# Where matmul operands begin in SBUF: an adaLN attention and LoRA mixture kernel, with its buffers moved by up to 512 bytes

## The chip, the cores and the metric

The kernel runs on one core of a Trainium2 chip. The metric is the device time of one execution in microseconds (us), lower is better. All inputs, outputs and weights are float32.

## The reference

```python
h = layernorm(x) * (1 + ca) + sa                    # x is 4 x 1024 x 256; sa, ca, ... from silu(c) @ wmod
xn = layernorm(h) * gamma + beta
q, k, v = xn @ qkv[:, :256], xn @ qkv[:, 256:512], xn @ qkv[:, 512:]
x = x + ga * (softmax(causal(q @ k.T / 16)) @ v @ o_proj + h)
h = layernorm(x) * (1 + cb) + sb
gate, up = h @ Wg.T, h @ Wu.T                       # 256 -> 704
w = top-2 of softmax(h @ Wr.T) over 8 experts
y = (silu(gate) * up) @ Wd.T
for e in range(8):                                  # rank-16 adapters
    he = silu(gate + 2 * h @ Ag_e.T @ Bg_e.T) * (up + 2 * h @ Au_e.T @ Bu_e.T)
    y += 2 * w_e * (he @ Ad_e.T @ Bd_e.T)
out = x + gb * y
```

## The kernel before

Four batches of 1024 rows are worked through one after the other, each with an attention part (queries, scores, softmax, values) and a feed-forward part in two chunks of CH = 512 rows. Every engine has its own hand-written program, and semaphores tie the programs together, so the order of the instructions on each engine is fixed in the source.

Every large matmul is done in three. Each float32 operand is stored as two float32r tensors, a rounded `_hi` and the remainder `_lo`, and `product` multiplies hi by hi, lo by hi and hi by lo into the same PSUM bank:

```python
def mm(o, w, v, start, stop):
    return nc.tensor.matmul(o, w, v, start=start, stop=stop, skip_group_check=True)
def product(o, w, v, start, stop):
    mm(o, w[0], v[0], start, False)
    mm(o, w[0], v[1], False, False)
    return mm(o, w[1], v[0], False, stop)
```

In `mm`, `w` is the stationary operand: 128 columns of four bytes, 512 bytes in each partition, loaded into the array (the LDWEIGHTS of the profile). `v` is the moving operand, streamed through it: 512 columns (2,048 bytes in a partition) or 256 columns (1,024 bytes), fewer in a few places. While one matmul streams, the load for the next one runs. In the profile's rows the moving operand is the first name after the arrow, and the stationary one the second: `ps<-xT_hi,wgT_hi` streams `xT_hi` past a slice of `wgT_hi`.

The streams that matter, with the number of float32r matmuls of each in the whole kernel:

- 512 columns: `tm` past `bgT` and `buT` (576) and `ring` past `adT` (272), the adapters; `xT` past `wgT`, `wuT` (528) and `aT` (96), gate, up and adapter inputs; `xT` past `wqk` (96), the queries; `xT` past `qT` (144, and 48 each with 384, 256 and 128 columns), the scores.
- 256 columns: `vv` past `pT` (432), probabilities by values; `wdT` past `ring` (544), the down projection; `wvo` past `xT` (192), the values; `bdT` past `tm` (108), the last adapter product.

All slices of an operand that the matmuls take begin a multiple of 512 bytes after the buffer's start (`wr_both` of the router aside). So where an operand begins, modulo 512 bytes, is settled by its buffer's address, and that by the order in which the `sb(...)` lines declare the buffers, since each is put behind the one before it. Of an instruction this text calls **distance** the moving operand's first byte less the stationary operand's first byte, modulo 512.

Of the kernel before, what the change touches and what calls it, by code (L numbers as in the profile page):

```python
# [17 lines left out]
def adaln_attention_moe_lora(nc, x, qkv, o_proj, gamma, beta, Wg, Wu, Wd, Wr, Ag, Bg, Au, Bu, Ad, Bd, c, wmod, out):  # L18
    fp32 = mybir.dt.float32
    f32r = mybir.dt.float32r  # L20
# [7 lines left out]
    P = 128  # L28
    B, S, D = x.shape
    F = Wg.shape[1]  # L30
    E = Wr.shape[1]
    ER = Ag.shape[1]
    R = ER // E
    KT = D // P
    NT = S // P
# [3 lines left out]
    FT = -(-F // P)  # L39
# [14 lines left out]
    ctx = ExitStack()  # L54
    with ctx:
        def sb(name, shape, dt, where=ctx):
            return where.enter_context(nc.sbuf_tensor(name, shape, dt))

        def sem(name):
            return ctx.enter_context(nc.semaphore(name))  # L60


        wqk = [sb(f"wqk_{h}", [P, KT, D], f32r) for h in ("hi", "lo")]
        wvo = [sb(f"wvo_{h}", [P, KT, D], f32r) for h in ("hi", "lo")]
        wvo_full = sb("wvo_full", [P, KT, D], fp32)

# [2 lines left out]
        s_wr = sb("s_wr", [P, KT, E], fp32)  # L69

        WEIGHTS = {"wgT": [P, KT, FP], "wuT": [P, KT, FULL], "aT": [P, 2, KT, ER], "bgT": [P, FP], "buT": [P, FP],
                   "wdT": [P, FT, D], "adT": [P, FT, ER], "bdT": [P, D]}
        raw_ctx = ExitStack()
        with raw_ctx:
            raw = {n: sb(f"{n}_raw", shape, fp32, raw_ctx) for n, shape in WEIGHTS.items()}
        low = {n: sb(f"{n}_lo", shape, f32r) for n, shape in WEIGHTS.items()}
        high = {n: sb(f"{n}_hi", shape, f32r) for n, shape in WEIGHTS.items()}
        wgT, wuT, aT, bgT, buT, wdT, adT, bdT = [[high[n], low[n]] for n in WEIGHTS]
        ident = sb("ident", [P, P], fp32)
        identb = sb("identb", [P, P], bf16)  # L80
        causal = sb("causal", [P, P], bf16)
# [13 lines left out]
        xs = sb("xs", [P, NT, D], fp32)  # L95
        zb = sb("zb", [P, NT, D], fp32)
        xr = sb("xr", [P, NT, D], fp32)
        xT = [sb(f"xT_{h}", [P, 3, KT, CH], f32r) for h in ("hi", "lo")]
        tr_full = sb("tr_full", [P, 2, CH], fp32)
        t_split = [t[:, 1, :, :] for t in xT]  # L100
# [12 lines left out]
        nr_i = sb("nr_i", [P, NT], i32)  # L113
        neg_mean = sb("neg_mean", [P, NT], fp32)
        shift = sb("shift", [P, NT], fp32)
        rowmax = sb("rowmax", [P, NT], fp32)
        rowsum = sb("rowsum", [P, NT], fp32)
        rinv = sb("rinv", [P, NT], fp32)
        lg = sb("lg", [P, TC, E], fp32)
# [10 lines left out]
        at_ctx = ExitStack()  # L130
        with at_ctx:
            qT = [sb(f"qT_{h}", [P, KT, S], f32r, at_ctx) for h in ("hi", "lo")]
            spread_ctx = ExitStack()
            with spread_ctx:
                gate_spread = sb("gate_spread", [P, 2 * KT * B, P], fp32, spread_ctx)
            vv = [sb(f"vv_{h}", [P, NT, D], f32r, at_ctx) for h in ("hi", "lo")]
            stage_ctx = ExitStack()
            with stage_ctx:
                s_qkvT = sb("s_qkvT", [P, 3, KT, D], fp32, stage_ctx)
                s_o = sb("s_o", [P, KT, D], fp32, stage_ctx)  # L140
                s_mod = sb("s_mod", [P, KT, 6 * D], fp32, stage_ctx)
                s_scb = sb("s_scb", [P, KT, B, P], fp32, stage_ctx)
            pT = [sb(f"pT_{h}", [P, 2, NT, P], f32r, at_ctx) for h in ("hi", "lo")]
            probs = sb("probs", [P, 2, S], fp32, at_ctx)

# [4 lines left out]
        with mask_ctx:  # L150
# [2 lines left out]
            sb("pick_gap", [P, TC, ER], fp32, mask_ctx)  # L153
            pick_er = sb("pick_er", [P, 2, TC, ER], fp32, mask_ctx)
        ring = [sb(f"ring_{h}", [P, RING, CH], f32r) for h in ("hi", "lo")]
        tm = [sb(f"tm_{h}", [P, 4, CH], f32r) for h in ("hi", "lo")]
        act_s = sb("act_s", [P, 2, CH], fp32)
        hid = sb("hid", [P, HID, CH], fp32)
# [1493 lines left out]
```

## Time and profile before

| | |
|---|---|
| time, median of 3 runs | 684.72 us (684.32 to 684.94) |
| the profiled execution's own time | 683.82 us |
| its span, first to last instruction | 682.0 us |
| TensorE busy (matmul) | 660.4 us, 97% of the span, 3890 matmuls |
| VectorE, GpSimd, ScalarE busy | 452.6, 367.8, 360.2 us |
| mean granted TensorE clock | 0.997 of full speed |

Matmuls are pipelined, so the records of neighbours overlap: one of 512 columns is on record for some 0.39 us and the next begins 0.23 us after it. What a matmul costs in a stream is the **step** from its start to the next one's, and a step is read from the timeline: the last start less the first, over the number of steps between them. Starts are printed to 0.01 us, so a mean over 12 steps is good to about 1 ns, and one over 24 to half of that.

### The profile page before, as it was taken

The numbers are of one execution on the slowest core, as the hardware profiler recorded it, in microseconds if no ns is written. First come the engines' busy times: TensorE is split into PE (matmuls) and PEld (weight loads), VectorE is DVE, ScalarE is ACT, GpSimd is POOL, SyncE is SP. The second block draws the span as 40 slices with busy tenths as digits, with TensorE's granted clock in tenths as the row PEclk, the third lists the DMA queues.
The fourth block names the chain that finished last, engine by engine and source line by source line (L and its number), as shares of the span: only waits on it lengthen the run. The fifth ranks groups of instructions, "written<-read, shape, count | busy, mean of one in ns | idle before, by whom it ended". The sixth has DMA issues, their size and how long they took to land.

```text
span 682.0 us, 10913 instructions
## 1 busy us (share of the span) xinstructions
PE 660.4 (97%) x3890; PEld 562.2 (82%) x3890; DVE 452.6 (66%) x1146; ACT 360.2 (53%) x646; POOL 367.8 (54%) x442
## 2 busy tenths in 40 slices
PE   8799999999999999999999999999999999999996
PEld 6588977888879987888879897888888997788885
DVE  5857675579886766468877677548977657537323
ACT  1766475645554546555455446564445446554543
POOL 0199266538658335548576316655766535633644
PEclk9999999999999999999999999999999999999999
DMA  8400010000000010000000001000000000000000
GB/s 303 134 1 2 1 62 0 2 1 32 0 1 32 1 63 1 0 1 32 0 1 32 1 17 48 0 1 32 1 0 14 19 1 1 1 1 1 32 0 32
DMA packets 15031, 15.47 MB, mean 23 GB/s; under 512 B 1792, under 2 KB 13696, under 8 KB 14976
## 3 DMA queue, kind: packets, MB, share of 16 engines
q1 hardware_dynamic: 14976, 14.76, 6.6%
q8 instruction: 31, 0.51, 0.3%
q14 instruction: 24, 0.20, 0.1%
HBM read 10.57 MB, written 4.19 MB: 22 GB/s over the span
## 4 chain that ended last, share of the span: by engine, by line
PE 85%; DVE 8%; ACT 2%; POOL 2%; issue 2%; DVEq 0%; POOLq 0%; ACTq 0%
PE ps L1240 79%; PE ps L1249 6%; DVE hid L1090 1%; DVE rstd L827 1%; DVE xr L854 1%; POOL ring_lo L457 1%; DVE zb L842 1%; ACT act_s L707 1%; DVE mv L834 1%; DVE tr_full L854 0%; DVE stat L851 0%; DVE nr_a L826 0%; DVE nr_a L825 0%; DVE hid L1088 0%; ACT xr L569 0%
## 5 line engine op out<-in xcount | busy, mean ns | idle before, releaser
L457 POOL TENSOR_TENSOR ring_lo<-hid,ring_hi 128x512 fp32r<-128x512 f32 x144 | 187.8, 1309 | 120.0 <-ACT ring_hi L715 119.1
L1090 DVE TENSOR_TENSOR hid<-act_s,ps 128x512 f32<-128x512 f32 x120 | 82.0, 684 | 94.3 <-ACT act_s L707 93.5
L707 ACT ACTIVATE act_s<-ps 128x512 f32<-128x512 f32 x120 | 71.8, 598 | 127.7 <-PE ps L1240 127.2
L715 ACT ACTIVATE ring_hi<-hid 128x512 fp32r<-128x512 f32 (+1 forms) x144 | 90.3, 627 | 15.1 <-DVE hid L1088 7.8
L1240 PE MATMUL ps<-wdT_hi,ring_hi 128*128 128x256 f32 x192 | 53.1, 282 | 0.0
L1240 PE MATMUL ps<-wdT_lo,ring_hi 128*128 128x256 f32 x192 | 52.5, 279 | 0.0
L449 POOL TENSOR_TENSOR xT_lo<-tr_full,xT_hi 128x512 fp32r<-128x512 f32 x28 | 35.9, 1297 | 30.4 <-ACT xT_hi L579 30.4
L1240 PE MATMUL ps<-tm_hi,bgT_hi 128*128 128x512 f32 x96 | 39.7, 414 | 5.3 <-DVE hid L1090 5.3
L1240 PE MATMUL ps<-wdT_hi,ring_lo 128*128 128x256 f32 x160 | 44.7, 279 | 0.0
L1240 PE MATMUL ps<-vv_hi,pT_hi 128*128 128x256 f32 x144 | 43.3, 301 | 0.1
L464 POOL TENSOR_TENSOR xr<-xr,y_gb 128x256 f32<-128x256 f32 x31 | 22.1, 742 | 34.4 <-DVE y_gb L1125 34.4
L1240 PE MATMUL ps<-vv_lo,pT_hi 128*128 128x256 f32 x144 | 40.6, 282 | 0.0
L1240 PE MATMUL ps<-vv_hi,pT_lo 128*128 128x256 f32 x144 | 40.6, 282 | 0.0
L1240 PE MATMUL ps<-xT_hi,wgT_hi 128*128 128x512 f32 x96 | 38.7, 403 | 0.0
L993 DVE TENSOR_REDUCE rowmax<-ps 128x1 f32<-128x128 f32 (+7 forms) x32 | 24.1, 754 | 21.9 <-PE ps L1240 21.9
L655 ACT ACTIVATE pT_hi<-ps 128x512 fp32r<-128x512 f32 (+3 forms) x48 | 21.7, 487 | 31.9 <-PE ps L1249 31.8
L1240 PE MATMUL ps<-ring_hi,adT_hi 128*128 128x512 f32 x96 | 38.2, 398 | 0.0
L1240 PE MATMUL ps<-xT_lo,wgT_hi 128*128 128x512 f32 x96 | 38.0, 396 | 0.0
L1240 PE MATMUL ps<-xT_hi,wgT_lo 128*128 128x512 f32 x96 | 38.0, 396 | 0.0
L1240 PE MATMUL ps<-tm_hi,buT_hi 128*128 128x512 f32 x96 | 37.9, 395 | 0.0
L1240 PE MATMUL ps<-tm_hi,buT_lo 128*128 128x512 f32 x96 | 37.9, 395 | 0.0
L1240 PE MATMUL ps<-tm_lo,bgT_hi 128*128 128x512 f32 x96 | 37.9, 395 | 0.0
(232 smaller groups left out, 2009.2 us busy)
## 6 DMA issues: line engine op xcount, KB each, us to landing
out<-xr SPq DMA_DIRECT2D x7, 512.0 KB, 2.9
xs<-in_L_attn_x SPq DMA_DIRECT2D x3, 1024.0 KB, 5.2
xs<-in_L_attn_x SPq DMA_DIRECT2D x2, 512.0 KB, 4.3
s_mod<-in_L_wmod SPq DMA_DIRECT2D x2, 512.0 KB, 8.0
s_qkvT<-in_L_attn_qkv SPq DMA_DIRECT2D x1, 768.0 KB, 8.0
wgT_raw<-in_L_ffn_Wg SPq DMA_DIRECT2D x1, 704.0 KB, 8.0
wuT_raw<-in_L_ffn_Wu SPq DMA_DIRECT2D x1, 640.0 KB, 8.9
wdT_raw<-in_L_ffn_Wd SPq DMA_DIRECT2D x1, 640.0 KB, 6.7
```

Source lines behind the costliest of these rows:

```text
L449: pool.tensor_sub(dst[1], tr_full[:, q % 2, :], dst[0].bitcast(fp32)).then_inc(tr_lo.sem, 1)
L457: pool.tensor_sub(ring[1][:, place(n), :], hid[:, n % HID, :], ring[0][:, place(n), :].bitcast(fp32)).then_inc(h_lo.sem, 1)
L464: pool.tensor_add(xr[:, i, :], xr[:, i, :], y_gb[:, i % 2, :]).then_inc(out_ready.sem, 1)
L655: nc.scalar.activation(pT[0][:, t % 2, j0:j0 + nj, :].rearrange("p j s -> p (j s)"), ps[:, 4 + e % 2, 0:nj * P], ACT.Copy).then_inc(pt_hi. ...
L707: nc.scalar.activation(act_s[:, n % 2, :], ps[:, 2 * (n % 2), :], ACT.Silu).then_inc(silu_ready.sem, 1)
L715: nc.scalar.activation(ring[0][p0:P, place(n), :], hid[p0:P, n % HID, :], ACT.Copy).then_inc(h_hi.sem, 1)
L827: link(V.scalar_tensor_tensor(y, a, 1.5, y, ALU.add, ALU.mult))
L834: last = V.bn_aggr(mv[:, i, :], stat[:, i, :])
L993: V.tensor_reduce(rowmax[:, i:i + 1], banks[:, 0:w], X, ALU.max, negate=True).then_inc(rowmax_ready.sem, 1)
L1090: V.tensor_mul(hid[:, n % HID, :], act_s[:, n % 2, :], ps[:, 2 * (n % 2) + 1, :]).then_inc(h_ready.sem, 1)
L1240: return nc.tensor.matmul(o, w, v, start=start, stop=stop, skip_group_check=True)
L1249: return nc.tensor.transpose(o, src, idn)
```

## The change

Unused buffers ("gaps") are declared between the others, `adT` is put ahead of `wdT`, and `rowmax` is moved. No instruction is added, removed or moved on any engine: engine by engine the two programs have the same instructions with the same waits in the same order. Only addresses differ.

```diff
--- before.py
+++ after.py
@@ -60,7 +60,13 @@
             return ctx.enter_context(nc.semaphore(name))
 
 
+        def gap(name, size, where=ctx):
+
+            sb(name, [P, size // 4], fp32, where)
+        gap("gap_wqk", 128)
         wqk = [sb(f"wqk_{h}", [P, KT, D], f32r) for h in ("hi", "lo")]
+        rowmax = sb("rowmax", [P, NT], fp32)
+        gap("gap_wvo", 288)
         wvo = [sb(f"wvo_{h}", [P, KT, D], f32r) for h in ("hi", "lo")]
         wvo_full = sb("wvo_full", [P, KT, D], fp32)
 
@@ -69,13 +75,23 @@
         s_wr = sb("s_wr", [P, KT, E], fp32)
 
         WEIGHTS = {"wgT": [P, KT, FP], "wuT": [P, KT, FULL], "aT": [P, 2, KT, ER], "bgT": [P, FP], "buT": [P, FP],
-                   "wdT": [P, FT, D], "adT": [P, FT, ER], "bdT": [P, D]}
+                   "adT": [P, FT, ER], "wdT": [P, FT, D], "bdT": [P, D]}
+
+        def weights(tag, dt, where=ctx):
+
+            made = {}
+            for n, shape in WEIGHTS.items():
+                if n == "wdT":
+                    gap(f"gap_wdT_{tag}", 320, where)
+                made[n] = sb(f"{n}_{tag}", shape, dt, where)
+            return made
         raw_ctx = ExitStack()
         with raw_ctx:
-            raw = {n: sb(f"{n}_raw", shape, fp32, raw_ctx) for n, shape in WEIGHTS.items()}
-        low = {n: sb(f"{n}_lo", shape, f32r) for n, shape in WEIGHTS.items()}
-        high = {n: sb(f"{n}_hi", shape, f32r) for n, shape in WEIGHTS.items()}
-        wgT, wuT, aT, bgT, buT, wdT, adT, bdT = [[high[n], low[n]] for n in WEIGHTS]
+            raw = weights("raw", fp32, raw_ctx)
+        low = weights("lo", f32r)
+        gap("gap_high", 192)
+        high = weights("hi", f32r)
+        wgT, wuT, aT, bgT, buT, adT, wdT, bdT = [[high[n], low[n]] for n in WEIGHTS]
         ident = sb("ident", [P, P], fp32)
         identb = sb("identb", [P, P], bf16)
         causal = sb("causal", [P, P], bf16)
@@ -95,6 +111,7 @@
         xs = sb("xs", [P, NT, D], fp32)
         zb = sb("zb", [P, NT, D], fp32)
         xr = sb("xr", [P, NT, D], fp32)
+        gap("gap_xT", 32)
         xT = [sb(f"xT_{h}", [P, 3, KT, CH], f32r) for h in ("hi", "lo")]
         tr_full = sb("tr_full", [P, 2, CH], fp32)
         t_split = [t[:, 1, :, :] for t in xT]
@@ -113,7 +130,6 @@
         nr_i = sb("nr_i", [P, NT], i32)
         neg_mean = sb("neg_mean", [P, NT], fp32)
         shift = sb("shift", [P, NT], fp32)
-        rowmax = sb("rowmax", [P, NT], fp32)
         rowsum = sb("rowsum", [P, NT], fp32)
         rinv = sb("rinv", [P, NT], fp32)
         lg = sb("lg", [P, TC, E], fp32)
@@ -140,6 +156,7 @@
                 s_o = sb("s_o", [P, KT, D], fp32, stage_ctx)
                 s_mod = sb("s_mod", [P, KT, 6 * D], fp32, stage_ctx)
                 s_scb = sb("s_scb", [P, KT, B, P], fp32, stage_ctx)
+            gap("gap_pT", 448, at_ctx)
             pT = [sb(f"pT_{h}", [P, 2, NT, P], f32r, at_ctx) for h in ("hi", "lo")]
             probs = sb("probs", [P, 2, S], fp32, at_ctx)
 
@@ -153,6 +170,7 @@
             sb("pick_gap", [P, TC, ER], fp32, mask_ctx)
             pick_er = sb("pick_er", [P, 2, TC, ER], fp32, mask_ctx)
         ring = [sb(f"ring_{h}", [P, RING, CH], f32r) for h in ("hi", "lo")]
+        gap("gap_tm", 512)
         tm = [sb(f"tm_{h}", [P, 4, CH], f32r) for h in ("hi", "lo")]
         act_s = sb("act_s", [P, 2, CH], fp32)
         hid = sb("hid", [P, HID, CH], fp32)
```

What it makes of the starts and distances in bytes modulo 512, worked out from the sizes and the order of the declarations:

| moving past stationary | columns | matmuls | starts before | distance before | starts after | distance after |
|---|---|---|---|---|---|---|
| `tm` past `bgT`, `buT` | 512 | 576 | 256, 320 | 448 | 0, 256 | 256 |
| `ring` past `adT` | 512 | 272 | 256, 320 | 448 | 0, 256 | 256 |
| `xT` past `wgT`, `wuT`, `aT` | 512 | 624 | 224, 320 | 416 | 0, 256 | 256 |
| `xT` past `wqk` | 512 | 96 | 224, 128 | 96 | 0, 256 | 256 |
| `xT` past `qT` | 128 to 512 | 288 | 224, 256 | 480 | 0, 0 | 0 |
| `vv` past `pT` | 256 | 432 | 256, 256 | 0 | 0, 448 | 64 |
| `wvo` past `xT` | 256 | 192 | 128, 224 | 416 | 64, 0 | 64 |
| `wdT` past `ring` | 256 | 544 | 320, 256 | 64 | 64, 0 | 64 |
| `bdT` past `tm` | 256 | 108 | 320, 256 | 64 | 64, 0 | 64 |

## Rows read from the trace of the kernel before

**Rows 1.** The page: busy time and share of the span, the granted clock, and the chain's shares by engine

```profile
PE 660.4 (97%) x3890; PEld 562.2 (82%) x3890; DVE 452.6 (66%) x1146; ACT 360.2 (53%) x646; POOL 367.8 (54%) x442
...
PEclk9999999999999999999999999999999999999999
...
PE 85%; DVE 8%; ACT 2%; POOL 2%; issue 2%; DVEq 0%; POOLq 0%; ACTq 0%
```

**Rows 2.** TensorE matmuls grouped by form: count, busy us, mean ns of one

```profile
L1240 PE MATMUL ps<-wdT_lo,ring_hi 128*128 128x256 f32 x192 | 52.5, 279 | 0.0
...
L1240 PE MATMUL ps<-vv_lo,pT_hi 128*128 128x256 f32 x144 | 40.6, 282 | 0.0
...
L1240 PE MATMUL ps<-tm_hi,bgT_hi 128*128 128x512 f32 x96 | 39.7, 414 | 5.3 <-DVE hid L1090 5.3
...
L1240 PE MATMUL ps<-xT_hi,wgT_hi 128*128 128x512 f32 x96 | 38.7, 403 | 0.0
...
L1240 PE MATMUL ps<-s_mod,s_scb 128*128 128x512 f32 x16 | 7.6, 596 | 0.0
```

**Rows 3.** Timeline, 512 columns, `tm` and `ring` moving: start us, duration

```profile
330.10 0.39 PE L1240 MATMUL ps<-ring_hi,adT_hi 128*128 128x512 f32 x1
...
332.90 0.39 PE L1240 MATMUL ps<-xT_hi,wgT_hi 128*128 128x512 f32 x1
333.13 0.39 PE L1240 MATMUL ps<-xT_lo,wgT_hi 128*128 128x512 f32 x1
333.36 0.40 PE L1240 MATMUL ps<-xT_hi,wgT_lo 128*128 128x512 f32 x1
333.60 0.40 PE L1240 MATMUL ps<-xT_hi,wgT_hi 128*128 128x512 f32 x1
333.83 0.39 PE L1240 MATMUL ps<-xT_lo,wgT_hi 128*128 128x512 f32 x1
```

**Rows 4.** Timeline, 512 columns, `xT` moving, `wgT` and `wuT` stationary

```profile
316.06 0.39 PE L1240 MATMUL ps<-xT_hi,wgT_hi 128*128 128x512 f32 x1
...
321.67 0.28 PE L1240 MATMUL ps<-wdT_hi,ring_hi 128*128 128x256 f32 x1
```

**Rows 5.** Timeline, 512 columns, `xT` moving, `wqk` stationary

```profile
356.40 0.39 PE L1240 MATMUL ps<-xT_hi,wqk_hi 128*128 128x512 f32 x1
...
358.96 0.40 PE L1240 MATMUL ps<-xT_hi,wqk_lo 128*128 128x512 f32 x1
```

**Rows 6.** Timeline, 512 columns, `xT` moving, `qT` stationary (scores)

```profile
67.82 0.40 PE L1240 MATMUL ps<-xT_hi,qT_hi 128*128 128x512 f32 x1
...
70.39 0.40 PE L1240 MATMUL ps<-xT_hi,qT_lo 128*128 128x512 f32 x1
```

**Rows 7.** Timeline, 256 columns, `vv` moving, `pT` stationary

```profile
76.20 0.28 PE L1240 MATMUL ps<-vv_lo,pT_hi 128*128 128x256 f32 x1
...
79.08 0.28 PE L1240 MATMUL ps<-vv_lo,pT_hi 128*128 128x256 f32 x1
```

**Rows 8.** Timeline, 256 columns, `wdT` moving, `ring` stationary, two passages

```profile
280.57 0.28 PE L1240 MATMUL ps<-wdT_hi,ring_hi 128*128 128x256 f32 x1
...
283.29 0.39 PE L1240 MATMUL ps<-tm_hi,bgT_hi 128*128 128x512 f32 x1
...
284.68 0.28 PE L1240 MATMUL ps<-wdT_hi,ring_hi 128*128 128x256 f32 x1
...
287.51 0.40 PE L1240 MATMUL ps<-tm_hi,bgT_hi 128*128 128x512 f32 x1
```

**Rows 9.** Timeline, 256 columns, `wvo` moving, `xT` stationary

```profile
203.54 0.28 PE L1240 MATMUL ps<-wvo_hi,xT_hi 128*128 128x256 f32 x1
...
206.23 0.28 PE L1240 MATMUL ps<-wvo_hi,xT_lo 128*128 128x256 f32 x1
```

**Rows 10.** Timeline, 512 columns, float32 operands, four in a row

```profile
27.40 1.88 PE L1240 MATMUL ps<-s_mod,s_scb 128*128 128x512 f32 x4
```

**Rows 11.** Waits of TensorE: us in total, times, longest us

```profile
PE ps L1240 <- DVE hid L1090: 5.3, 4, 1.3
```

## The prediction

> **What bounds the kernel now.** The first view is the page. TensorE is busy for 97% of the span, its clock is granted in full in every slice, and the chain of work that ended last lies on it for 85% [rows 1]. No other engine is near: VectorE is next with 66%. Of the waits only one group is worth a word, 5.3 us in four waits for a hidden tile [rows 11]. So the time is made of what one matmul in a stream costs, and that is read from the timeline as the step between two starts; the mean duration of the grouped view follows it (282 ns for `vv`, 279 ns for `wdT`, both with 256 columns [rows 2]), but overlaps.
>
> The steps, family by family, with the distance before the change:
>
> - 512 columns at 448, `tm` and `ring`: 330.10 to 332.90 over 12 steps, 233.3 ns [rows 3].
> - 512 columns at 416, `xT` past gate and up weights: 316.06 to 321.67 over 24 steps, 233.8 ns [rows 4].
> - 512 columns at 96, queries: 356.40 to 358.96 over 11 steps, 232.7 ns [rows 5].
> - 512 columns at 480, scores: 67.82 to 70.39 over 11 steps, 233.6 ns [rows 6].
> - 256 columns at 0, `vv` past `pT`: 76.20 to 79.08 over 24 steps, 120.0 ns [rows 7].
> - 256 columns at 64, `wdT` past `ring`: 113.3 ns (280.57 to 283.29) in one passage of 24 steps and 117.9 ns (284.68 to 287.51) in the next [rows 8].
> - 256 columns at 416, `wvo` past `xT`: 203.54 to 206.23 over 23 steps, 117.0 ns [rows 9].
>
> [...]
>
> **What the change does, part by part.** It adds no instruction and moves none, on any queue; the DMAs, and the operands of VectorE, ScalarE and GpSimd, keep their sizes and their order. That these engines might run differently at other addresses I cost at nothing: they hide behind TensorE, at 66% or less [rows 1], and no row shows an address at work on them. What is left is the steps of TensorE.
>
> *256 columns.* `vv` (432 matmuls) goes from distance 0 to 64. By the slower of the two passages at 64 it gains 120.0 less 117.9, 2.1 ns, 0.9 us in all; by the faster one 6.7 ns, 2.9 us. I take the slower, since the faster one is a single passage of two. `wvo` (192) goes from 416 to 64 and loses 0.9 ns each, 0.2 us. `wdT` and `bdT` (652) stay at 64: nothing, unless what stands before them puts them all into the fast passage, which would be worth up to 4.6 ns each, 3.0 us.
>
> *512 columns.* 1,568 matmuls go to distance 256, which the trace doesn't show. The nearest rows are the four families, at 96, 416, 448 and 480, all within 1.1 ns of each other. They speak for little sensitivity, but all lie within 96 bytes of 0 on one side or the other, and 256 is as far from them as a distance can be. [...] Being so flat, the nearest rows weigh most: from their mean, 233.4, I go a tenth of the way to the stream without loss, 2 ns, to 231.4. Then `tm` and `ring` give 848 by 1.9 ns, 1.6 us; `xT` past gate, up and adapter weights 624 by 2.4, 1.5 us; the queries 96 by 1.3, 0.1 us. The scores (288) go from 480 to 0. I cost them at nothing; if 0 is as bad for them as for `vv` they lose 2.1 ns each, 0.6 us.
>
> *Sum.* 1.6 + 1.5 + 0.1 + 0.9 - 0.2 = 3.9 us of TensorE's time. The chain lies on TensorE for 85% [rows 1]; in the rest, the starts of batches and the waits for hidden and residual tiles [rows 11], faster matmuls only make the wait begin sooner. 0.85 by 3.9 is 3.3 us. The profiled execution took 683.82 us, so it would take 680.5; it lies 0.9 us under the median of the runs, 684.72, from which the same 3.3 us give 681.4.
>
> [...] What the rows show: the step of a 256-column stream differs with the buffers though the shapes are the same, 120.0 against 117.9 and 113.3 [rows 7, 8]. [...]
>
> **The rivals.**
>
> [...] Gains over 8 us: 0.16.
>
> *Nothing that can be measured.* The 512-column steps stay at 233 to 234, and `vv` gives 0.9 less 0.2 us, by 0.85 0.6 us: 684.1. For it: the flat rows 3 to 6, and that the same distance 64 gives two steps, so that history rather than address may decide. Chance 0.30.
>
> *Slower.* The new distance makes the 512-column streams lock to the slow step: at 238 ns, within what a printed 0.24 can mean, 1,568 by 4.6 is 7.2 us, less 0.7 from the 256-column streams, by 0.85 5.5 us: 690.2. It decides from a step of 235 ns on: 1.5 ns by 1,568 is 2.4 us, which eats the 0.7 and 1.4 us more. For it: such steps are in the `xT` run already. Against: there they stand beside shorter ones, and the mean is 233.8 [rows 4]. Chance 0.18.
>
> **How the numbers follow.** A measurement of this kernel tells 0.2%, 1.4 us, from no change. Small gains, 1.4 to 8 us with 681.4 in them, have 0.36; large gains 0.16; nothing measurable 0.30; slower 0.18. So faster is 0.52, same 0.30, slower 0.18. The range runs from 670, which leaves out about 0.12 of the large gains, to 687, which leaves out the worse part of the slower cases, 0.07. The forecast's own range is 677 to 683.3.
>
> **What the profile after would show.** In the grouped view, the 256-column rows of `vv` at 279 in place of 282 ns and those of `wdT` unchanged; the 512-column rows of `tm`, `xT` and `ring` some 2 ns shorter each; in the timeline a step of 231 to 232 ns where it was 233.3. The waits of TensorE should grow by less than 1 us together. The prediction is wrong if a 512-column step at 256 is under 229 or over 234 ns, or if `vv` at 64 stays at 120.

## The result

| | before | after |
|---|---|---|
| median | 684.58 us (684.32 to 684.94, 4 runs) | 678.14 us (677.35 to 678.65, 4 runs) |
| span of the profiled execution | 682.0 us | 676.6 us |
| ratio to before | | 0.9907, 95% interval 0.9892 to 0.9921 |

The change is worth 6.4 us, 0.93%. The forecast was 681.4 us, 3.3 us faster: the right sign, half the size, and inside the stated range.

The page of the changed kernel, to be held against [rows 1]:

```profile
span 676.6 us, 10913 instructions
...
PE 654.0 (97%) x3890; PEld 561.9 (83%) x3890; DVE 451.3 (67%) x1146; ACT 360.0 (53%) x646; POOL 367.9 (54%) x442
...
PE 85%; DVE 7%; ACT 2%; POOL 2%; issue 2%; DVEq 0%; POOLq 0%; ACTq 0%
```

TensorE is busy for 6.4 us less, still for 97% of the span; the chain lies on it for 85%, as before. The grouped view, to be held against [rows 2] (out, moving, stationary; count; busy us, mean ns of one):

```profile
L1258 PE MATMUL ps<-wdT_lo,ring_hi 128*128 128x256 f32 x192 | 52.6, 280 | 0.0
...
L1258 PE MATMUL ps<-vv_lo,pT_hi 128*128 128x256 f32 x144 | 40.2, 279 | 0.0
...
L1258 PE MATMUL ps<-tm_hi,bgT_hi 128*128 128x512 f32 x96 | 39.5, 411 | 5.6 <-DVE hid L1108 5.6
...
L1258 PE MATMUL ps<-xT_hi,wgT_hi 128*128 128x512 f32 x96 | 38.4, 400 | 0.0
```

`vv` went from 282 to 279 ns and `xT` past `wgT` from 403 to 400, `tm` past `bgT` from 414 to 411; `wdT`, whose distance is unchanged, from 279 to 280. These means hold the matmuls that waited, so the steps say more. A passage of `tm` and `ring` in the timeline, 18 matmuls of 512 columns from first to last, to be held against [rows 3]:

```profile
183.04 0.39 PE L1258 MATMUL ps<-ring_hi,adT_hi 128*128 128x512 f32 x1
...
187.12 0.39 PE L1258 MATMUL ps<-ring_hi,adT_hi 128*128 128x512 f32 x1
```

4.08 us over 18 steps are **226.7 ns, where it was 233.3**. But a stream doesn't step so from its start. The same two buffers 5 us earlier, right behind the down projection:

```profile
178.17 0.40 PE L1258 MATMUL ps<-tm_hi,bgT_hi 128*128 128x512 f32 x1
178.41 0.39 PE L1258 MATMUL ps<-tm_lo,bgT_hi 128*128 128x512 f32 x1
178.63 0.39 PE L1258 MATMUL ps<-tm_hi,bgT_lo 128*128 128x512 f32 x1
178.86 0.40 PE L1258 MATMUL ps<-tm_hi,buT_hi 128*128 128x512 f32 x1
179.10 0.39 PE L1258 MATMUL ps<-tm_lo,buT_hi 128*128 128x512 f32 x1
179.33 0.40 PE L1258 MATMUL ps<-tm_hi,buT_lo 128*128 128x512 f32 x1
179.56 0.28 PE L1258 MATMUL ps<-wdT_hi,ring_hi 128*128 128x256 f32 x1
```

1.39 us over 6 steps are 231.7 ns, with single steps from 0.22 to 0.24: the steps of a stream wander for some ten matmuls before they settle. Over all streams of `tm`, `ring` and `xT` in the feed-forward part, steps over 245 ns left out, the mean of the first step is 233.0 ns, of the tenth 226.9 and of the twentieth 226.8 (before 234.0, 233.6 and 233.6), and most streams of this kernel are 6 to 24 matmuls long. `vv` past `pT` and `wdT` past `ring`, against [rows 7] and [rows 8]:

```profile
76.31 0.28 PE L1258 MATMUL ps<-vv_lo,pT_hi 128*128 128x256 f32 x1
...
79.14 0.28 PE L1258 MATMUL ps<-vv_lo,pT_hi 128*128 128x256 f32 x1
```

```profile
279.36 0.28 PE L1258 MATMUL ps<-wdT_hi,ring_hi 128*128 128x256 f32 x1
...
282.18 0.39 PE L1258 MATMUL ps<-tm_hi,bgT_hi 128*128 128x512 f32 x1
```

2.83 us over 24 steps, 117.9 ns (120.0 before), and 2.82 us over 24, 117.5 (this passage had 113.3 before). The whole saving is seen between two waits that come once in a batch, here two batches apart, first in the changed kernel and then in the kernel before:

```profile
264.23 0.50 PE L1258 MATMUL ps<-tm_hi,bgT_hi 128*128 128x512 f32 x1 [1.40 <-DVE hid L1108]
...
581.10 0.50 PE L1258 MATMUL ps<-tm_hi,bgT_hi 128*128 128x512 f32 x1 [1.41 <-DVE hid L1108]
```

```profile
265.20 0.50 PE L1240 MATMUL ps<-tm_hi,bgT_hi 128*128 128x512 f32 x1 [1.31 <-DVE hid L1090]
...
585.30 0.50 PE L1240 MATMUL ps<-tm_hi,bgT_hi 128*128 128x512 f32 x1 [1.31 <-DVE hid L1090]
```

316.87 us against 320.10, 1.6 us a batch, 6.5 us in four. The wait itself grew from 1.31 to 1.41 us.

The two profiled spans differ by less, 5.4 us, because of the start of the changed kernel's profiled execution. The 110 bfloat16 matmuls that come first took 8.79 us there and 7.90 before: 48 of their steps were of 107 ns before the step fell to 56, where before it were 31. And eight of the first batch's query matmuls fell on a stretch at half the clock (granted 0.50), 0.43 us a step, where before it were four. From the first matmul of the scores on, the kernel is 6.2 us shorter.

```profile
2.37 8.79 PE L1258 MATMUL ps<-identb 128*128 128x128 bf16 x110 [2.37 <-POOL identb L420]
```

```profile
2.37 7.90 PE L1240 MATMUL ps<-identb 128*128 128x128 bf16 x110 [2.37 <-POOL identb L402]
```

Adding up every step of a family from start to start gives where the time came from, in us saved: `xT` past gate, up and adapter weights 2.5, `tm` 2.2, `ring` 0.9, scores 0.3, `vv` 0.9; `wvo` 0.1; `wdT` and `bdT` lose 0.2 each. The queries read 0.6 more, from the half clock at the start. Without the steps over 245 ns (a wait, the half clock, or the passage to another shape), the 512-column families step at 228.0 to 229.4 ns (233.2 to 234.1 before), the scores at 231.1 (233.0).

### The profile page after: what moved, and what is told of

It is laid out like the page before. It is cut to its first block, busy times and chain, and to the rows that moved or that the text cites. A ratio compares the mean times of both kernels' runs of the same rounds, so it can differ in the third digit from the quotient of the medians.

```text
span 676.6 us, 10913 instructions
## 1 busy us (share of the span) xinstructions
PE 654.0 (97%) x3890; PEld 561.9 (83%) x3890; DVE 451.3 (67%) x1146; ACT 360.0 (53%) x646; POOL 367.9 (54%) x442
## 4 chain that ended last, share of the span: by engine, by line
PE 85%; DVE 7%; ACT 2%; POOL 2%; issue 2%; DVEq 0%; POOLq 0%; ACTq 0%
PE ps L1258 79%; PE ps L1267 6%; DVE hid L1108 1%; DVE xr L872 1%; POOL ring_lo L475 1%; DVE zb L860 1%; ACT act_s L725 1%; DVE stat L994 0%; DVE topi L1053 0%; DVE stat L869 0%; DVE hid L1106 0%; ACT xr L587 0%; DVE mv L852 0%; DVE xr L1003 0%; POOL nr_a L437 0%
## 5 line engine op out<-in xcount | busy, mean ns | idle before, releaser
L1258 PE MATMUL ps<-tm_hi,bgT_lo 128*128 128x512 f32 x96 | 37.7, 392 | 0.0
```

## The experiments

Experiments 1, 2, 8 and 9 are kernels that compute nothing of the reference and only stream matmuls; each ran once, with the clock granted in full (1.00). The others are versions of the whole kernel, timed several times.

**1. The distance by itself.** First 200 bfloat16 matmuls of 128 columns, with 49 steps of 107 ns before the step falls to 56, then each of 16 distances, with the stationary operand at 0.

```
for name, n, _, _, order in SECTIONS:            # order as in product: (0, 0), (0, 1), (1, 0)
    ...
    for k in range(COUNT):                       # 36
        a, b = order[k % len(order)]
        mm(ps[:, k % 6, 0:n], s[:, a, :], m[:, b, 0:n])
```

> This kernel computes nothing of the reference: it copies x to the output and runs 32 streams of 36 float32r matmuls on TensorE, in the order of slices that product has. In all of them the stationary operand begins at 0 modulo 512; the moving one at 0, 32, ... 480 (buffers a to p), first with 512 columns, then with 256. Theory 1, the distance between the two decides: at 512 columns the step, once settled, is 233 ns at 0, 64, 96, 416, 448, 480 (to 1 ns, as in the kernel before) and 226.7 ns at 256, with a region around 256 that is as fast; at 256 columns it is 120.0 at 0 and 117.7 or 113.3 at 64. Theory 2, only the start of the moving operand itself decides (0 modulo 512 after the change, 224 or 256 before): 226.7 ns at 0 and 233 ns at 224 and 256. If neither holds, all 512-column streams have the same step.

Measured, mean of the last 16 steps of each stream, ns:

| distance modulo 256 | 0 | 32 | 64 | 96 | 128 | 160 | 192 | 224 |
|---|---|---|---|---|---|---|---|---|
| 512 columns | **226.7** | 233.4 | 228.9 | 233.2 | 232.9 | 234.7 | 233.4 | 233.3 |
| 256 columns | 120.0 | 117.6 | 117.8 | 119.9 | 118.7 | 118.5 | **113.3** | 118.3 |

The two halves of the 512 bytes agree to 0.1 ns at every distance: the period is 256 bytes. At most distances the steps run in short cycles, so that a mean of 16 is good to about 0.5 ns (at 96 bytes 231, 231, 238 ns again and again; at 160 a cycle of seven with a mean of 234.3). The grouped view of this kernel shows it in the durations (buffers a, c, f and g are at 0, 64, 160 and 192):

```profile
L96 PE MATMUL ps<-m_f,s_f 128*128 128x512 f32 x36 | 8.7, 398 | 0.0
...
L96 PE MATMUL ps<-m_g,s_g 128*128 128x512 f32 x36 | 8.6, 398 | 0.0
...
L96 PE MATMUL ps<-m_a,s_a 128*128 128x512 f32 x36 | 8.4, 392 | 0.0
...
L96 PE MATMUL ps<-m_a,s_a 128*128 128x256 f32 x36 | 4.6, 285 | 0.0
...
L96 PE MATMUL ps<-m_c,s_c 128*128 128x256 f32 x36 | 4.5, 282 | 0.0
...
L96 PE MATMUL ps<-m_g,s_g 128*128 128x256 f32 x36 | 4.4, 279 | 0.0
```

6 ns lie between a and g, for 512 columns one way and for 256 the other. The mean durations follow the steps (392 and 398 ns for 226.7 and 233.4; 279, 282 and 285 for 113.3, 117.8 and 120.0) and are longer than them by some 165 ns, since a record overlaps the ones behind it. Theory 1 holds in that the distance decides, but two of its values were wrong: with 512 columns 0 is as fast as 256, not slow, and 64 steps at 228.9 ns, not 233. 233.4 at 192, 234.7 at 160 and 233.2 at 96 are within 1 ns of what the kernel before had at 448, 416 and 96.

**2. Distance or start, own load or next.** The same with other buffers and pairs:

```
for n, pairs in SECTIONS:             # (stationary, moving) buffers, such as [('v', 'v'), ('w', 'w')]
    for k in range(COUNT):            # 48
        a, b = pairs[k % len(pairs)]
        ...
        mm(ps[:, k % 6, 0:n], s[:, j, sc:sc + P], m[:, j, mc:mc + n])
```

> Nothing of the reference here either: streams of 48 matmuls. Buffers a to g have distances 256, 260, 264, 272, 240, 248, 252 with the stationary operand at 0; h to l have distance 256 at other starts (272 and 16, 288 and 32, 320 and 64, 384 and 128, 0 and 256). Theory 1: h to l all settle at 226.7 ns, since only the distance counts; theory 2, starts count: only those whose moving operand begins at 0 (l), or at a multiple of 256 (a, l), do. The last four streams alternate two buffers, v (both operands at 0) and w (both at 256). If what meets is a moving operand and the load for the NEXT matmul, then v past v followed by w past w (own distance 0, distance to the next load 256) is fast, 226.7 ns, and the crossed pairs (own distance 256, to the next load 0) are slow, 233 ns; if a matmul's own two operands count, it is the other way round. With 256 columns: 120.0 ns where the distance that counts is 0.

The five streams at a distance of 256 with other starts: 233.4 for 272 less 16, and 226.6 or 226.7 for the four whose operands both start at multiples of 32. So at this distance the starts don't matter, as long as both operands begin at a multiple of 32 bytes; the buffers of the kernel always do. At distances of 240, 248, 252, 260, 264 and 272, which are no multiples of 32, the steps were 236.7, 230.0, 226.6, 236.7, 233.4 and 231.7: single columns matter. The alternating streams were all at 226.7 and 120.0 and say nothing, since 0 and 256 turned out to be the same distance.

**3 and 4. One part of the change at a time.** The 512-column part alone:

```diff
-        gap("gap_wvo", 288)
+        gap("gap_wvo", 640)
...
+        gap("gap_wgT", 160)
...
-            gap("gap_pT", 448, at_ctx)
...
-        gap("gap_tm", 512)
```

> The changed kernel with the 256-column streams put back to the distances of before (vv past pT 0, wvo past xT 416), all 512-column streams at 256. Theory 1, the gain is that of the 512-column streams: the ratio to the kernel before is 0.992 to 0.993 (5 to 5.5 of the 6.4 us). Rival, the gain came mainly from the 256-column streams or from their better starting phase: 0.996 or more.

Measured: 678.61 us, ratio 0.9919 (0.9905 to 0.9933), at the edge of theory 1's range and far from the rival's. And the 256-column part alone, put into the kernel before:

```diff
+        gap("gap_wvo", 160)
...
+        gap("gap_wgT", 352)
...
+            gap("gap_pT", 448, at_ctx)
...
+        gap("gap_tm", 512)
```

> The kernel before with only the 256-column streams at distance 64 (vv past pT, wvo past xT), all 512-column streams at the distances of before. Theory 1: 0.3 to 1.0 us faster, ratio 0.9985 to 0.9995. Rival: 0.996 or less. If the two parts add up, this gain and that of the 512-column part together are 6.4 us.

Measured: 683.27 us, ratio 0.9983 (0.9974 to 0.9992), a little more than expected. Each profile moved only where its part is. The 512-column part, then the 256-column part:

```profile
L1257 PE MATMUL ps<-vv_lo,pT_hi 128*128 128x256 f32 x144 | 40.6, 282 | 0.0
...
L1257 PE MATMUL ps<-xT_hi,wgT_hi 128*128 128x512 f32 x96 | 38.4, 400 | 0.0
```

```profile
L1247 PE MATMUL ps<-vv_lo,pT_hi 128*128 128x256 f32 x144 | 40.1, 279 | 0.0
...
L1247 PE MATMUL ps<-xT_hi,wgT_hi 128*128 128x512 f32 x96 | 38.7, 403 | 0.0
```

`xT` at 400 and `vv` at 282 in the one, 403 and 279 in the other. Of 684.3 us, 0.81% and 0.17% are 5.5 and 1.2 us, together 6.7 where the change has 6.4: they add up within the intervals.

The 512-column part also shows what becomes of time saved in the steps. Its span is 5.6 us shorter (676.4). From the first matmul of the scores on, TensorE's steps without a wait sum to 6.0 us less than before, those with a wait to 0.7 us more, and the kernel is 5.3 us shorter.

**5. All starts moved, no distance changed.** The kernel before with 32 unused bytes ahead of everything:

```diff
+        sb("gap_all", [P, 32 // 4], fp32)
         wqk = [sb(f"wqk_{h}", [P, KT, D], f32r) for h in ("hi", "lo")]
```

> The kernel before with one unused buffer of 32 bytes ahead of all others: every operand begins 32 bytes later, xT at 256 modulo 512 and tm, ring at 288, every distance is as it was. Theory 1, distances count: ratio 1.000, and 233 ns steps in all 512-column streams. Theory 2, the start of the moving operand counts (after the change it is at 0 modulo 512): the streams of xT, now at a multiple of 256, step at 227 to 229 ns, 728 matmuls by 5 ns, ratio 0.995.

Measured: 684.09 us, ratio 0.9999 (0.9990 to 1.0008), with the durations of before to 1 ns:

```profile
L1241 PE MATMUL ps<-vv_lo,pT_hi 128*128 128x256 f32 x144 | 40.7, 283 | 0.0
...
L1241 PE MATMUL ps<-xT_hi,wgT_hi 128*128 128x512 f32 x96 | 38.7, 403 | 0.0
```

Theory 2, that the start of the moving operand counts, is out: the streams of `xT`, now at 256, kept their step.

**6 and 7. The distance at which the sweep was fastest.** For 256 columns the sweep has 192, not 64. First only `wdT` and `bdT`, from the changed kernel:

```diff
-                    gap(f"gap_wdT_{tag}", 320, where)
+                    gap(f"gap_wdT_{tag}", 448, where)
...
-        gap("gap_high", 192)
+        gap("gap_high", 64)
...
-        gap("gap_xT", 32)
+        gap("gap_xT", 160)
```

> The changed kernel with only wdT and bdT moved to a distance of 192 modulo 256 (652 of the 1,276 matmuls). Theory 1: about half of the further gain, 2.0 to 2.9 us, ratio 0.9865 to 0.988. Rival as above: 0.989 to 0.991.

Measured: 676.74 us, ratio 0.9893 (0.9878 to 0.9908). That is in the rival's range, and the interval overlaps that of the changed kernel (0.9892 to 0.9921); by the profiles it is 0.9 us shorter than the changed kernel from the first matmul of the scores on, where theory 1 wanted 2.0 to 2.9. Then `vv` and `wvo` as well:

```diff
-        gap("gap_wvo", 288)
+        gap("gap_wvo", 160)
...
+        gap("gap_wgT", 128)
...
-            gap("gap_pT", 448, at_ctx)
+            gap("gap_pT", 64, at_ctx)
```

> All large 512-column streams at a distance of 0 modulo 256 (as after the change), all of the feed-forward and value streams with 256 columns at 192 modulo 256, where the sweep settled at 113.3 ns. Theory 1, the step follows the distance modulo 256: 1,276 matmuls step 3 to 4.4 ns shorter than in the changed kernel, 3.8 to 5.6 us, so a ratio to the kernel before of 0.983 to 0.986. Rival: in the kernel the 256-column streams are too short to settle, or waits of TensorE on the other engines take the gain back; then 0.989 to 0.991, as the changed kernel.

Measured: 675.51 us, ratio 0.9870 (0.9855 to 0.9885), the fastest version here and clear of the changed kernel, but between the two ranges: neither theory 1's 0.983 to 0.986 nor the rival's. Its timeline says why: `vv`, then `wdT` twice:

```profile
234.19 0.28 PE L1259 MATMUL ps<-vv_lo,pT_hi 128*128 128x256 f32 x1
...
237.70 0.28 PE L1259 MATMUL ps<-vv_hi,pT_lo 128*128 128x256 f32 x1
...
120.63 0.28 PE L1259 MATMUL ps<-wdT_hi,ring_hi 128*128 128x256 f32 x1
...
123.38 0.39 PE L1259 MATMUL ps<-tm_hi,bgT_hi 128*128 128x512 f32 x1
...
282.65 0.28 PE L1259 MATMUL ps<-wdT_hi,ring_hi 128*128 128x256 f32 x1
...
285.48 0.39 PE L1259 MATMUL ps<-tm_hi,bgT_hi 128*128 128x512 f32 x1
```

`vv` steps at 113.2 ns (3.51 us over 31 steps). `wdT` has 114.6 in the first passage (2.75 over 24: five steps at 116 to 122 ns, then 113.3) and 117.9 in the second (2.83 over 24), at the same distance. So 192 has both of the steps that 64 had before the change. Each passage of `vv` starts with a longer step, 0.20 us, while `wdT` mostly comes right behind a 512-column stream; its mean without waits is 117.1 ns in this kernel, 117.9 in the changed one and 117.2 before.

What chooses between the two steps is finer than the order of the program. Before the change, the passage of [rows 8] at 280.57 us comes in every batch, with the same buffers and the same matmuls ahead of it. It stepped at 113.3 ns in the first, second and fourth batch and at 117.5 (2.82 us over 24) in the third:

```profile
440.56 0.28 PE L1240 MATMUL ps<-wdT_hi,ring_hi 128*128 128x256 f32 x1
...
443.38 0.40 PE L1240 MATMUL ps<-tm_hi,bgT_hi 128*128 128x512 f32 x1
```

The six matmuls of `xT` ahead of it differed by a few ns there: 232, 237, 238, 230, 232 ns a step from the second on, in the other batches 234, 235, 233, 232, 233 to within 1 ns.

**8 and 9. Where the loss itself comes from.** Two more streaming kernels, with fewer stationary columns, with bfloat16, and with two pairs of buffers in turn that are 128 bytes apart; `c` is the number of stationary columns. A loss is counted against 213.4 ns for 512 columns. That is an estimate from the bfloat16 streams of experiment 9: 512 columns step at 215.8 ns, 256 at 109.1, so 256 columns more cost 106.7 ns, and twice that is 213.4. The steps of distance 0 and 192 in the sweep, 226.7 and 233.4 ns, less that are the 13 and 20 ns of the first text:

```diff
-        mm(ps[:, k % 6, 0:n], s[:, j, sc:sc + P], m[:, j, mc:mc + n])
+        mm(ps[0:c, k % 6, 0:n], s[:, j, sc:sc + c], m[:, j, mc:mc + n])
```

> Nothing of the reference: streams of 36 matmuls, as in the first two kernels of this kind. (a) Two pairs in turn, v (both operands at 0) and w (both at 128). v past v then w past w has own distance 0 and distance 128 to the next load; crossed it is own 128, next 0. If a matmul and the NEXT load meet: 233 ns (512 columns) and 118.7 (256) for the first, 226.7 and 120.0 for the crossed one; if a matmul's own two operands count, the other way round. (b) Distances 0 (a) and 192 (b) with 128, 64 and 32 stationary columns. If the loss comes from the load running beside the stream, it shrinks with the load: 512 columns at 0 lose 13 ns with 128 columns, some 7 with 64 and 3 with 32. If it is the moving stream's own, it stays at 13 (and 20 at 192). (c) 384 and 128 moving columns: 384 at 0 is shorter than at 192 by 5 to 7 ns; 128 is bound by the load, 109 to 113 ns, at both.

Measured, 512 columns, settled steps in ns: with 128, 64 and 32 stationary columns 226.7, 229.7, 231.7 at distance 0 and 233.3, 231.0, 231.7 at 192. The grouped view has the outer four (a at 0, b at 192; 128*32 is 32 stationary columns):

```profile
L91 PE MATMUL ps<-m_a,s_a 128*128 128x512 f32 x36 | 8.4, 392 | 0.0
...
L91 PE MATMUL ps<-m_b,s_b 128*128 128x512 f32 x36 | 8.6, 398 | 0.0
...
L91 PE MATMUL ps<-m_a,s_a 128*32 128x512 f32 x36 | 8.5, 395 | 0.0
...
L91 PE MATMUL ps<-m_b,s_b 128*32 128x512 f32 x36 | 8.5, 395 | 0.0
```

A load of a quarter of the columns doesn't lose a quarter as much. It loses 18 ns against 213.4, where the full load at distance 0 loses 13, and 0 and 192 are equal. So the loss doesn't follow the length of the load. But at 192 the shorter loads do gain, by 2.3 and 1.6 ns. 384 columns: 173.3 at 0, 176.6 at 192, half the difference expected; 128 columns: 111.7 at both, 1.6 ns less than the fastest step of twice the columns, 113.3; no run shows that it is the load that holds it there. The alternating streams gave 236.7 (own distance 0, 128 to the next load) and 230.0 (own 128, next 0): the order of the two is the one expected if the next load counts, but neither value is one of the plain streams'. At 256 columns both gave 116.7.

The plain streams of 256 columns are on record too. With 128, 64 and 32 stationary columns they settle at 120.0, 113.3 and 120.0 ns at distance 0, and at 117.8, 119.0 and 116.7 at 192. The first of the latter is the stream that stepped at 113.3 in the sweep, with the two slices of each operand taken in another order, and here it has the slower of its two steps, 283 ns in the grouped view against 279:

```profile
L91 PE MATMUL ps<-m_b,s_b 128*128 128x256 f32 x36 | 4.5, 283 | 0.0
```

> Nothing of the reference: streams of 36 matmuls. (a) bfloat16 operands, 512 and 256 columns: the loss belongs to four-byte columns, so no loss, 214 to 216 ns and 107 to 109 ns (or 112 if the load binds); if it belongs to the output, four bytes a column in either case, 227 to 233 ns. (b) float32r, 512 columns, only 32 stationary columns, the moving operand at 0, 32, ... 224 with the stationary one at 0 (buffers a to h): if the distance acts through the load alone, all eight give the 231.7 ns that 0 and 192 gave before; if the moving operand's own start matters, they differ by some ns. (c) The same with the moving operand at 0 and 128 in turn: if the jump between one stream and the next costs, it is over 231.7 by some 3 ns. (d) The two alternating streams of the last kernel of this kind again, 236.7 and 230.0 ns. (e) 96 stationary columns at 0 and 192: between the values for 128 and 64, 228 and 232 ns.

Measured: bfloat16 215.8 and 109.1 ns (distance 0 alone), 2.4 ns over the 213.4 and 106.7 of the estimate and 10.9 under the fastest float32r step of 512 columns, 226.7, with four bytes a column in the output as before; float32r with 32 stationary columns between 230.0 and 240.0, the slowest at 224 (buffer h); turns of 0 and 128 at one stationary start 231.7, so the jump costs less than 1 ns against the mean of the two alone, 231.7 and 230.0; the two alternating streams 236.7 and 230.0 again; 96 stationary columns 230.0 at 0 and 228.3 at 192.

```profile
L97 PE MATMUL ps<-m_half,s_half 128*128 128x512 bf16 x36 | 7.9, 379 | 0.0
...
L97 PE MATMUL ps<-m_half,s_half 128*128 128x256 bf16 x36 | 4.1, 273 | 0.0
...
L97 PE MATMUL ps<-m_h,s_h 128*32 128x512 f32 x36 | 8.8, 402 | 0.0
```

Of the two kinds of operand in these streams, the loss belongs to the four-byte one. The record of a bfloat16 load of 128 columns lasts 98 ns and that of a float32r load of 32 columns 108, nearly the same, yet the streams of 512 columns lose 2.4 and 17 to 27 ns. And even with a load of 32 columns the step changes with the distance. Neither simple account, the length of the load alone or the moving stream alone, fits.

## Why the prediction was half right

The step that failed is the size of the 512-column term. The mechanism, TensorE's steps and nothing else, was right.

**What bounds the kernel** held: the chain's share on TensorE is the same, the waits of TensorE sum to 17.7 us against 17.1, growing by less than the 1 us allowed for, and all of the gain is in steps of matmuls. Costing the other engines at nothing held too: their busy times moved by 1.3 us at most, VectorE's, and moving every start by 32 bytes gave 0.9999.

**The 512-column step** is the term that was mis-sized. The prediction took "a tenth of the way to the stream without loss, 2 ns, to 231.4", since "being so flat, the nearest rows weigh most". No run shows a float32r stream without loss, and no row showed what one would take; in its place the runs showed bfloat16 streams at 215.8 ns for 512 columns and 109.1 for 256, from which 213.4 ns is the estimate used here. The settled step is 226.7 ns, a third of the way from 233.4 to that, and the mean in the kernel about 229. It is under the 229 ns that the prediction had named as a sign of being wrong. The sweep shows what was wrong with the nearest rows: the period is 256 bytes, not 512, and the fast place is narrow, with 233 ns on both sides of it, at 224 and at 32. Modulo 256, the four families of before stood at 192, 160, 96 and 224, all on the flat part at 233 to 235. Their agreement told nothing of 0. No row pointed to a gain at 256 at all; the tenth was a guess, so the right sign was in part luck. The prediction had 3.2 us for `tm`, `ring`, `xT` and the queries; alone, the 512-column part was timed at 5.5 us. Had the streams all been settled it would have been 1,568 by about 6.7 ns, 10.5 us. Part of the rest goes in the entry of each short stream, as the timeline behind the down projection shows, and 0.7 us in longer waits. The scores, costed at nothing or a loss at their new distance 0, gained 0.3 us.

**The 256-column terms.** `vv` was right in sum: 0.9 us, and 120.0 to 117.9 ns in the passage shown. `wvo` was expected to lose 0.2 us and lost nothing. That `wdT` costs nothing as its distance stays was right in the experiment with the 256-column part alone; in the full change it and `bdT` lost 0.4 us. Before, three of its passages of 24 took the 113.3 ns step; after, only one of 12 did. That a few ns in the stream ahead decide this fits experiments 6 and 7, but no run changed that stream alone.

**The factor 0.85** came out about right. From the first matmul of the scores on, where the clock no longer differs, TensorE's steps without a wait sum to 6.8 us less in the changed kernel and those with a wait to 0.7 us more, so that 6.2 us remain, 0.90 of the 6.8. With the 512-column part alone it is 5.3 of 6.0, 0.88. So some of what the steps save goes into waits that begin sooner, as the prediction says. That this share must be the chain's share off TensorE is not shown: the two agree, and no run varied it.

**The rivals.** Large gains, over 8 us, with 0.16, were the nearest of the three, in that a third of what parts 233.4 ns from the estimate of 213.4 went in settled streams. That 256 is as far from the four families as a distance can be wasn't the reason: 0, in their midst, is as fast (226.7 and 226.6 ns in the sweep). "Nothing that can be measured" and "slower" rested on the flat rows and on single slow steps of 0.24 us (333.36 to 333.60 in [rows 3]), which are parts of a cycle (231, 231, 238 ns in the sweep at 96 bytes), not a state of its own.

**The distance itself.** Nothing but the distance of TensorE's own two operands differs between 226.7 and 233.4 ns in the sweep. So where its two float32r operands lie does change its step, by 6.7 ns of 226.7. The bfloat16 streams, at distance 0 alone, stepped at 215.8 ns for 512 columns and 109.1 for 256; the first is 11 ns below the best float32r stream.

**What stays open**: what a four-byte stream loses its time to. Not the output, not simply the length of the load, not the jump from one moving operand to the next. It was not tried without any load. Open too is which of the two steps a 256-column stream takes.

## What to carry to other kernels

Where a kernel is bound by float32r matmuls, place the operands: the moving operand's start less the stationary one's, modulo 256 bytes, at 0 for streams of 512 columns (226.7 ns in the sweep, 228.9 to 234.7 at the other multiples of 32), both starts at multiples of 32 (233.4 ns with both 16 bytes off). For 256 columns 192 was the best distance in the sweep, 113.3 ns, but the same distance also stepped at 117.8 ns, in another streaming kernel and in most passages of `wdT` (117.9 in the one shown), so measure it in place. It costs only unused bytes and was worth 1.3% here. Rows that agree at several values of a parameter show a plateau only if they sample its whole period, so before trusting them, sweep the parameter in a kernel that does nothing else. And a stream's step depends on how it was entered (231.7 ns over six steps behind the down projection, 226.7 settled): price it with the passages that stand in the kernel, short ones and those behind another shape, not with its settled step.

## What the runs showed of the hardware

- A float32r stream of 512 columns settles at 226.7 ns a matmul with the operands 0 modulo 256 bytes apart and at 228.9 to 234.7 at the other multiples of 32; 256 columns at 113.3 to 120.0. The order of the distances is not the same for the two sizes. bfloat16, tried at distance 0, steps at 215.8 and 109.1.
- Within 32 bytes it moves again: at 252, 256, 260 and 264 bytes 226.6, 226.7, 236.7 and 233.4 ns; and at 256 with both starts 16 bytes off a multiple of 32, 233.4.
- The same 256-column stream, with buffers at the same distance, has two steady steps, 113.3 and 117.8 ns. Once settled, none here was seen to change. One passage of the program, the same in every batch, took 113.3 ns in three batches and 117.5 in one.
- A smaller load isn't always cheaper: with 32 stationary columns in place of 128 the 512-column step at distance 0 is 231.7 ns instead of 226.7. At 192 it is 231.7 instead of 233.3, and 256 columns at distance 0 go from 120.0 to 113.3 ns with 64 stationary columns.
